# Pairwise interaction tower: weights stationary and the batch moving for 460 of 780 pairs, with the sum over partitions on TensorE in four column groups

### What is the reference?

```python
e = jnp.stack([tbl_0[ids[:, 0]], tbl_1[ids[:, 1]], ...], axis=1)          # (1024, 40, 64)
vi = x[:, i_idx, :]                                                        # i < j, all 780 pairs
vj = x[:, j_idx, :]
viW = jnp.einsum('bpd,pde->bpe', vi, W)
out = jnp.einsum('bpe,bpe->bp', viW, vj)
...
h = jnp.concatenate([z, dense_ctx], axis=1)                                # (1024, 796)
h = jnp.maximum(h @ W_top1 + b_top1, 0.0)                                  # 512
h = jnp.maximum(h @ W_top2 + b_top2, 0.0)                                  # 256
y = h @ W_top3
```

### Which lines change?

The batch is now done in three passes of 2, 2 and 4 tiles. 320 of the pairs (fields below 8, or below 16 for the last four stages, against the fields of the stage) stay as before, with the batch on the partitions ("rows"). For the other 460 the matrices are stationary, two at a time (64x128), and the transposed batch moves: the result has two pairs' 64 values on the 128 partitions and the batch along the columns ("fields"; "own" for the pair inside a stage). VectorE multiplies that with the transposed fields, which now all stay in SBUF for a pass, and TensorE sums over the partitions with a matrix of ones and zeros of 128x32, which puts a block's two sums into two rows of one of four 32-row column groups of a PSUM bank. ScalarE copies a full bank straight into the input of the first layer, so that these pairs need no transpose. VectorE reduces only the row pairs that GpSimd has halved, or that it sums alone; the TensorE folds are gone. The buffers, the quotas, the rehearsal's rules and the rows of the first layer's weights follow from that. Cut to its core:

```diff
-PASSES = ((0, 1), (1, 2), (2, 4), (4, 8))
+PASSES = ((0, 2), (2, 4), (4, 8))
 TURN_BANKS = 2
 TURN_SLOTS = 3
 PRODUCT_SLOTS = 10
-FOLDED = 16
 SCALAR_PAIRS = 4
-X_SLOTS = 3
-W_SLOTS = 4
+W_SLOTS = 3
+STAGED_SLOTS = 6
+FIELD_TILES = 6
+GROUP = 32
+LATER_BLOCK = 16
+RUN = 7
 UNITS_AHEAD = 2
-LAG = {"vector": 6, "tensor": 6}
-MLP_FROM, MLP_PACE = 8, 1.2
-GATHER_SLACK = 9000
-PACE = 1.55
-QUOTA = ({"scalar": 0.40, "tensor": 0.35, "gpsimd": 0.00, "vector": 0.25},
-         {"scalar": 0.50, "tensor": 0.17, "gpsimd": 0.23, "vector": 0.10},
-         {"scalar": 0.38, "tensor": 0.21, "gpsimd": 0.25, "vector": 0.16},
-         {"scalar": 0.44, "tensor": 0.05, "gpsimd": 0.40, "vector": 0.11})
-BACKLOG = {"scalar": 11200, "tensor": 7500, "gpsimd": 7500, "vector": 4800}
-HALVE_TWICE = 0.7
-def blocks(F, D):
-    width = BANK // D
-    found = []
-    for k in range(F // 2):
-        cuts = [*range(0, 2 * k, width), 2 * k]
-        found.append([(a, b) for a, b in zip(cuts, cuts[1:])])
-    return found
-def column_pairs(F, D):
-    found = []
-    for k, spans in enumerate(blocks(F, D)):
-        for a, b in spans:
-            found += [(i, 2 * k + g) for g in range(2) for i in range(a, b)]
-        found.append((2 * k, 2 * k + 1))
-    return found
+X_AHEAD = 5
+LAG = 10
+MLP_PACE = 1.0
+GATHER_SLACK = 6000
+PACE = 1.2
+QUOTA = ({"scalar": 0.88, "gpsimd": 0.10, "vector": 0.02},
+         {"scalar": 0.60, "gpsimd": 0.40, "vector": 0.00},
+         {"scalar": 0.69, "gpsimd": 0.31, "vector": 0.00})
+BACKLOG = {"scalar": 17920, "gpsimd": 4500, "vector": 8000}
+HALVE_TWICE = 2.0
...
+class Layout:
+    def __init__(self, F, D):
+        self.F, self.D = F, D
+        self.width = BANK // D
+        self.combos = [(k, b) for k in range(F // 2) for b in range(self.row_blocks(k))]
+        self.rows = len(self.combos) * 2 * self.width
+        self.row_tiles = -(-self.rows // P)
+        self.block_of = {}
+        for k in range(F // 2):
+            for m in range(self.first(k), k):
+                for g in range(2):
+                    self.block_of[k, m, g] = len(self.block_of)
+            if k % 2:
+                for g in range(2):
+                    self.block_of[k, k, g] = len(self.block_of)
+        self.per_tile = 4 * GROUP // 2
+        self.sum_tiles = -(-len(self.block_of) // self.per_tile)
+        self.tiles = self.row_tiles + self.sum_tiles
+        self.dense = self.rows - (self.row_tiles - 1) * P
+    def row_blocks(self, k):
+        return 0 if k < 4 else 1 if k < LATER_BLOCK else 2
+    def first(self, k):
+        return self.row_blocks(k) * self.width // 2
+    def width_of(self, k):
+        return 2 * k * self.D + (2 * self.D if k % 2 else 0)
+    def offset(self, k):
+        return sum(self.width_of(j) for j in range(k))
+    def place(self, q):
+        r = q % self.per_tile
+        return q // self.per_tile, r % 4, r // 4
+    def last_step(self, tile, group):
+        blocks = min(self.per_tile, len(self.block_of) - tile * self.per_tile)
+        return (blocks - 1 - group) // 4
...
+    def pair_rows(self):
+        found = {}
+        for n, (k, b) in enumerate(self.combos):
+            for g in range(2):
+                for j in range(self.width):
+                    c = n * 2 * self.width + g * self.width + j
+                    found[b * self.width + j, 2 * k + g] = c // P, c % P
+        for (k, m, g), q in self.block_of.items():
+            t, c, s = self.place(q)
+            for h in range(2):
+                if m < k:
+                    pair = 2 * m + h, 2 * k + g
+                elif g == h:
+                    pair = 2 * (k - 1 + g), 2 * (k - 1 + g) + 1
+                else:
+                    continue
+                found[pair] = self.row_tiles + t, GROUP * c + 2 * s + h
+        return found
...
+        self.cols = 2 * BANK if kind == "rows" else len(blocks) * wide
+        self.pairs = 16 if kind == "rows" else 0
+        self.how = "vector" if kind == "rows" else "tensor"
...
+    def stage_units(self, p, k):
+        layout = self.layout
+        wide = self.tiles_of(p) * P
+        step = max(1, BANK // wide)
+        rows = [Unit(p, k, "rows", tile=t, b=b) for b in range(layout.row_blocks(k)) for t in range(*PASSES[p])]
+        others = []
+        for m in range(layout.first(k), k, step):
+            ms = range(m, min(k, m + step))
+            others.append(Unit(p, k, "fields", m0=m, m1=ms[-1] + 1, wide=wide,
+                               blocks=[layout.block_of[k, j, g] for g in range(2) for j in ms]))
+        if k % 2:
+            others.append(Unit(p, k, "own", m0=k - 1, m1=k, wide=wide,
+                               blocks=[layout.block_of[k, k, g] for g in range(2)]))
+        at = [((j + 0.5) / len(rows), 0, unit) for j, unit in enumerate(rows)]
+        at += [((j + 0.5) / len(others), 1, unit) for j, unit in enumerate(others)]
+        return [unit for *_, unit in sorted(at, key=lambda e: e[:2])]
...
+            def fold():
+                f = sums_ready[0]
+                return run("cols", ("sum", f, 0), units[f].cols * 1.675 / 4 + 15, 200)
+            def unit():
+                return run("rows", ("unit", u), units[u].cols * 1.675 / 2 + 20, 200)
+            free = sum(map(slot_free, range(PRODUCT_SLOTS)))
+            if sums_ready and (mode[0] == "cols" or len(sums_ready) >= RUN or free <= 1
+                               or (not unit_ok and len(sums_ready) > 1) or u == len(units)):
+                return fold()
...
+        emb = sb("emb", [P, FIELD_TILES, FIELDS * D])
+        staged = sb("staged", [P, STAGED_SLOTS, NB, 2 * D])
         ident = sb("ident", [P, P])
-        w_sb = sb("w_sb", [P, W_SLOTS, (F - 1) * D])
-        xt = sb("xt", [P, X_SLOTS, WIDTH])
+        pick = sb("pick", [P, 2 * GROUP - 2])
+        w_sb = sb("w_sb", [P, W_SLOTS, F * D])
+        xt = sb("xt", [P, 2, F // 4 * BANK])
         prod = sb("prod", [P, PRODUCT_SLOTS, TURN_BANKS * BANK])
-        z = sb("z", [P, TILES, K1])
+        z = sb("z", [P, NB, layout.rows])
...
+        zacc = ps("zacc", [P, 2, BANK])
...
+                elif kind == "evac":
+                    p, b = divmod(n, layout.sum_tiles)
+                    wide = plan.tiles_of(p) * P
+                    c0 = PASSES[p][0] % NB * P
+                    act.wait_ge(folded, max(sum_count[u] for u in plan.in_bank[n]))
+                    if plan.half_of(p):
+                        act.wait_ge(mlp_acc, plan.last_h1 + 1)
+                    act.activation(zt[:, layout.row_tiles + b, c0:c0 + wide], zacc[:, n % 2, 0:wide],
+                                   ACT.Copy).then_inc(z_moved, 1)
...
+                    if unit.kind == "rows":
+                        while seen[p] < (unit.b + 1) * layout.width // 2:
+                            dve.wait_ge(gathered[p][seen[p]], 32 * plan.tiles_of(p))
+                            seen[p] += 1
                     dve.wait_ge(u_ready, n + 1)
                     if plan.slot_before[n] is not None:
                         wait_slot(dve, plan.slot_before[n])
-                    T, w = unit.tiles, (unit.i1 - unit.i0) * D
-                    e = emb[:, unit.tile:unit.tile + T, unit.i0 * D:unit.i1 * D]
-                    if unit.own:
-                        u_in = acc("unit", n)[:, 0, 0:T * w].rearrange("p (t c) -> p t c", t=T)
-                        v = product_of(n).rearrange("p (t c) -> p t c", t=T)
-                    elif T == 1:
-                        u_in = acc("unit", n)[:, :, 0:w]
+                    if unit.kind == "rows":
+                        u_in = acc("unit", n)[:, :, :]
                         v = product_of(n).rearrange("p (g c) -> p g c", g=2)
-                        e = e.broadcast_to([P, 2, w])
+                        e = emb[:, field_of(unit.tile), unit.b * BANK:(unit.b + 1) * BANK]
+                        e = e.unsqueeze(1).broadcast_to([P, 2, BANK])
+                    elif unit.kind == "own":
+                        u_in = acc("unit", n)[:, :, 0:wide]
+                        v = product_of(n).rearrange("p (g c) -> p g c", g=2)
+                        e = xt_of(p, unit.k - 1, unit.k + 1)
                     else:
-                        u_in = acc("unit", n)[:, :, 0:T * w].rearrange("p g (t c) -> p g t c", t=T)
-                        v = product_of(n).rearrange("p (t g c) -> p g t c", t=T, g=2)
-                        e = e.unsqueeze(1).broadcast_to([P, 2, T, w])
+                        M = unit.m1 - unit.m0
+                        u_in = acc("unit", n)[:, :, 0:M * wide]
+                        v = product_of(n).rearrange("p (g c) -> p g c", g=2)
+                        e = xt_of(p, unit.m0, unit.m1).rearrange("p m c -> p (m c)")
+                        e = e.unsqueeze(1).broadcast_to([P, 2, M * wide])
                     dve.tensor_tensor(v, u_in, e, ALU.mult).then_inc(prod_ready, 1)
...
+                    dst, w = acc(kind, n), w_sb[:, load % W_SLOTS, :]
```

(151 more changed lines are left out.)

345 lines of the change are left out of this document (192 added, 153 removed).

### What does the profiler show before the change?

How to read it: one execution, slowest core, us unless ns; L and a number is a source line. 1 busy time by engine, 2 the same in 40 slices (tenths; PEclk the granted TensorE clock), 3 DMA queues, 4 the chain that set the end, 5 groups by cost and what they waited for, 6 DMA issues and landing times.

```text
span 696.8 us, 13684 instructions
## 1 busy us (share of the span) xinstructions
PE 650.8 (93%) x3072; PEld 345.2 (50%) x3072; DVE 596.8 (86%) x805; ACT 639.8 (92%) x5095; POOL 531.7 (76%) x560
## 2 busy tenths in 40 slices
PE   3799999989999999999999989999999999889997
PEld 2455556445455544535465535554555553443454
DVE  1689988899989999999989999889999999999900
ACT  1479988999999999999999999999999999999972
POOL 6777777788888888888888889888898888654500
PEclk9999999999999999999999999999999999999999
DMA  4676516775154434321165232222202200000000
GB/s 115 171 224 214 173 42 174 235 244 169 34 156 142 135 121 142 105 78 28 25 184 153 62 97 64 69 70 77 81 12 82 88 14 13 6 2 1 0 0 1
DMA packets 25854, 66.27 MB, mean 95 GB/s; under 512 B 9488, under 2 KB 11664, under 8 KB 23725
## 3 DMA queue, kind: packets, MB, share of 16 engines
q1 hardware_dynamic: 15532, 54.89, 24.5%
q0 software_dynamic: 10240, 10.51, 7.5%
HBM read 65.37 MB, written 0.00 MB: 94 GB/s over the span
## 4 chain that ended last, share of the span: by engine, by line
PE 45%; POOL 11%; DVE 9%; issue 7%; ACT 5%; DMA 1%; DVEq 0%
PE uacc L723 26%; DVE prod L639 7%; PE uacc L767 7%; PE fold L739 7%; POOL prod L572 6%; POOL emb L561 5%; ACT prod L590 4%; DVE z L653 2%; PE uacc L772 2%; PE uacc L705 1%; DMA emb<-in_tbl,idx 1%; PE uacc L763 1%; PE uacc L777 1%; ACT emb L602 0%; PE uacc L758 0%
## 5 line engine op out<-in xcount | busy, mean ns | idle before, releaser
L590 ACT ACTIVATE prod<-prod 128x64 f32<-128x64 f32 x2484 | 593.8, 246 | 17.3 <-DVE prod L639 17.2
L639 DVE TENSOR_TENSOR prod<-uacc,emb 128x1024 f32<-128x1024 f32 (+5 forms) x485 | 468.7, 1008 | 56.8 <-PE uacc L723 46.4
L590 ACT ACTIVATION_READ_ACCUMULATOR prod<-prod 128x1 f32 x2484 | 478.5, 193 | 0.0
L723 PE MATMUL uacc<-w_sb,xt 64*128 64x512 f32 (+4 forms) x2080 | 428.3, 518 | 20.6 <-DVE prod L639 16.5
L561 POOL DMA_INDIRECT emb<-in_tbl,idx x320 | 303.3, 948 | 87.2 <-issue 74.5
L723 PEld LDWEIGHTS uacc<-w_sb,xt 64*128 64x128 f32 x2080 | 191.4, 188 | 208.8 <-DVE prod L639 95.2
L572 POOL TENSOR_TENSOR prod<-prod 128x512 f32<-128x512 f32 (+2 forms) x236 | 228.2, 971 | 40.9 <-DVE prod L639 30.3
L653 DVE TENSOR_REDUCE z<-prod 128x16 f32<-128x256 f32 (+6 forms) x256 | 132.1, 534 | 2.2 <-POOL prod L572 1.3
L739 PE MATMUL fold<-prod,ident 128*128 128x256 f32 (+3 forms) x496 | 129.4, 387 | 0.0
L739 PEld LDWEIGHTS fold<-prod,ident 128*128 128x128 f32 x496 | 82.3, 193 | 51.1 <-issue 36.1
L767 PE MATMUL uacc<-emb 128*128 128x256 f32 (+2 forms) x184 | 55.7, 441 | 0.0
(11 more groups left out here) (14 smaller groups left out, 32.8 us busy)
## 6 DMA issues: line engine op xcount, KB each, us to landing
emb<-in_tbl,idx POOLq DMA_INDIRECT x320, 2.5
w_sb<-in_weights SPq DMA_DIRECT2D x4, 1248.0 KB
w_sb<-in_weights SPq DMA_DIRECT2D x4, 1184.0 KB
w_sb<-in_weights SPq DMA_DIRECT2D x4, 1120.0 KB
w_sb<-in_weights SPq DMA_DIRECT2D x4, 1056.0 KB
w_sb<-in_weights SPq DMA_DIRECT2D x4, 992.0 KB
w_sb<-in_weights SPq DMA_DIRECT2D x4, 928.0 KB
w_sb<-in_weights SPq DMA_DIRECT2D x4, 864.0 KB
```

Of the source, the lines that this page charges most:

```text
L590: last = act.activation(pv[:, j * D:(j + 1) * D], pv[:, j * D:(j + 1) * D], ACT.Copy, accum_out=zv[:, j // unit.each, c:c + 1])
L639: dve.tensor_tensor(v, u_in, e, ALU.mult).then_inc(prod_ready, 1)
L723: last = pe.matmul(acc(kind, n)[:, 0 if unit.own else g, t * w:(t + 1) * w], xt[rows, s % X_SLOTS, b0:b0 + P], w_sb[rows, s % W_SLOTS, uni ...
```

### How long did it take before?

| | before |
|---|---|
| median of 3 runs | 699.83 us (698.47 to 700.39) |
| the profiled execution | 698.59 us, span 696.8 us |
| granted TensorE clock, mean | 0.995 |
| PE, busy | 650.8 us (93%) |
| PE, transposes of gathered rows (L705) | 33.5 us |
| PE, the three layers with their transposes (L758 to L777) | 84 us |
| ACT, busy | 639.8 us (92%) |
| DVE, busy | 596.8 us (86%) |
| POOL, busy | 531.7 us (76%) |

### What was expected?

The prediction took TensorE (PE) to set the pace: 336 us pairs, 101 sums, near 115 transposes and layers, 52 switches, about 604 us busy; plus 35 us idle gave 639. It predicted 637 us, range 600 to 685.

### What happened to the run time?

Change in run time: -6.5%.

The kernel after takes 656.01 us (median of 4 runs, 654.99 to 657.82), against 700.11 us before: a ratio of 0.935, 95% interval 0.9275 to 0.9427, or 44 us faster. The profiled execution took 657.82 us, with a span of 655.8 us. Some executions of the kernel before show a lower granted clock and take 710 us or more; they are left out of every ratio.

What follows compares the result with a forecast made beforehand.

Steps and rivals of the forecast that it cites:

- TensorE sets the pace: In the middle of the kernel before, TensorE, busy nine tenths or more of nearly every slice, was taken to set the time.
- The other engines' relief: ScalarE some 155 us fewer; VectorE about 500 us, from 597; both off the path.
- TensorE's work: TensorE's busy time over the whole kernel: about 604 us after the change, from 651.
- The columns of the pair matmuls and of the new sums: TensorE's pair columns, two at a time, 336 us; its new sums 101 us if four column groups overlap.
- Changes of kind: TensorE's switches between kinds of work: perhaps 180 after the change, at 0.29 us, 52 us.
- Transposes and layers: TensorE's transposes and layers stay near 115 us (33.5 and 84 before).
- The idling: TensorE's idle time: 46 us before, 35 us after with the start.
- The start: The first pass gathers two tiles per field, lengthening the slow start by about 10 us.
- Its waits for VectorE: TensorE's waits for VectorE get shorter as VectorE's load falls; no separate size given.
- The rival of the forecast: TensorE's new sums: column groups don't overlap, sums cost 403 us instead of 101, about 940 us; chance of slower 0.11.

### Why was the prediction right on the outcome and wrong on what held the kernel?

The prediction was 637 us, 600 to 685, with 0.87 on faster. The change measured 656 us, 44 us (6.5%) faster than 700.

**The main cause.** The kernel before was held by several engines side by side, GpSimd among them, and the change relieved all of them. Its four engines were filled nearly alike: TensorE 651 us busy of a span of 697, ScalarE 640, VectorE 597, and GpSimd 532 with 75 us of gaps between its gathers and only 30 us of waiting. The change takes work from all of them at once, 31, 155, 113 and 139 us. With half of TensorE's folds left out of the kernel before, TensorE was busy 28 us less and the kernel took 0.9886 of its time; with half of ScalarE's sums left out, 0.9966; with both, 0.9888; with a cut of VectorE's reductions added, 0.9938; with GpSimd's halvings cut alone by the same 139 us that the change saves, 1.0061. With all four cuts it took 0.9489. So neither GpSimd's relief alone nor the relief of the three others freed more than about 1%, and together they freed 5%. That last kernel and the one after are near each other in time (0.949 and 0.935) and in TensorE's busy time (615 and 619 us). Not shown is what each of TensorE, ScalarE and VectorE adds in that set, since no kernel had the other three cuts without theirs, and VectorE's work was never cut alone. The chains point to ScalarE: it had 5% of the chain before, 39% with the folds cut and 27% with GpSimd's halvings cut.

A second effect stands beside this. Where TensorE idled more, its granted clock fell: 0.975 with the first three cuts, 0.995 before. That hides at most 14 us of their gain (an estimate, 0.020 of 694 us), and even with it three cuts stay at 2.6%, half of what four gave at a clock of 0.985 to 0.992.

**"TensorE sets the pace" was the step that failed.** The forecast took the time as TensorE's busy time plus its idling. It was drawn from a busy share of 93% and from TensorE's 45% of the chain. ScalarE's 92% stood next to it, and the chain names one path only. With half of the folds left out, ScalarE went from 5% to 39% of the chain and nearly all of the 28 us saved became idling. The sum still came out near because the change relieved the others by more than it relieved TensorE: the forecast had counted on this for ScalarE and VectorE, and for GpSimd it was luck. The Trainium skill, in Perfetto Trace Analysis, section Identifying the Most-Contended Engine, takes the engine with the highest occupancy as the most contended one and says to optimize it first; TensorE's headroom it judges by its arithmetic rate and its weight loads, which were 50% busy here. By occupancy that engine was ScalarE with 92%, and half of its sums left out gave 0.3%. Neither TensorE's, ScalarE's nor GpSimd's relief alone gave more than 1.1%, so in this kernel the measurement asks for several at once.

**GpSimd was left out of the prediction altogether.** It is busy 76% by the profile's page, which looks like room. Its 0.3 us between gathers, 253 times, is not counted as busy, and its sums are on the way of VectorE's reductions. Three cuts without GpSimd's gave 0.9938; the fourth brought 0.9489. Had the change kept GpSimd's halvings, the forecast's reasoning would have said the same 637 us; no run tested that.

**The other engines' relief was right in size.** Forecast were 155 us less on ScalarE and VectorE at 500 us; measured, 155 us less and 484 us.

**TensorE's work was priced 15 us too low.** The forecast was 604 us busy, the measurement 619.3. Three parts of it moved, by 24, 5 and -13 us:

- The columns of the pair matmuls and of the new sums were forecast at 336 + 101 = 437 us, and they cost 461 us. A column costs 1.68 ns and not 1.64, which is 10 us. Four column groups do overlap, as the forecast asked: four matmuls of 512 columns take 1.06 us. But two alone take 1.05 us, and 16 of the 56 runs of sums in the last pass are a single unit, with two blocks. Counting the groups that stay empty, the fixed order has 70 times 512 and 132 times 256 column slots; at 1.68 ns that is 117 us, where full groups would be 103 us. That is 14 us more.
- Changes of kind were forecast as 180 at 0.29 us, 52 us. The order of matmuls in the trace has 323 (394 before). Pairs and sums together keep TensorE busy for 518 us, counted each time until the next kind starts; less the 461 us of columns that leaves 57 us, about 0.2 us for each change. So the count was too low, the price too high, and the product nearly right. The 0.29 us came from the length of one piece of work, whose end overlaps the start of the next.
- Transposes and layers were forecast at 115 us. In that count they were 114 us before and are 102 us after, 13 us less than forecast: the transposes of finished sums fell from 9 to 4 us, as the 460 pairs need none on their way into the layers, and this kind of work comes in 53 pieces where it came in 106.

The Trainium skill, in TensorE: Matmul & The Clock Gate, section Measured speedup vs the span model, has three column tiles with 512 columns run 2.38 times as fast. This trace agrees that column groups overlap: four of them did four matmuls in 1.06 us, where one pair of row halves, two matmuls, takes 1.02 us.

**The idling was forecast at 35 us and is 36.5 us, for the reasons given.** The start was to be 10 us longer: TensorE idles 24.3 us of the first 90 us, where it idled 15.3. Its waits for VectorE were to shrink: they are 5 us in total, where they were 25. What the forecast did not see is who holds TensorE now. In the first half that is in large part GpSimd, with its gathers of 1.25 us each and the halvings between them: it has 33% of the chain of waits of the kernel after, and 58% of its first 340 us. With half of the columns of the new sums left out, TensorE was busy 37 us less, the kernel took 639.7 us (one run), 16 us less, and GpSimd's share of the chain rose to 46%; with GpSimd's halvings cut as well, it took 626.8 us. In the last 100 us before the closing layers TensorE is busy without a gap. The windows of the kernel after (us; busy us and count of PE, PEld, DVE, ACT, POOL; granted clock, DMA share, GB/s):

```profile
180.00:340.00 160.00, 154.46 (x1231) 87.37 (x1230) 125.10 (x128) 108.97 (x829) 125.61 (x132) 1.00 0.39 116
340.00:520.00 180.00, 178.83 (x921) 73.73 (x920) 145.47 (x139) 136.10 (x1065) 112.72 (x118) 1.00 0.25 70
520.00:620.00 100.00, 100.00 (x464) 34.68 (x458) 80.97 (x77) 82.80 (x663) 18.04 (x18) 1.00 0.06 23
```

PE has 5.5 us of idling in the first of these stretches, 1.2 us in the second and none in the third, while GpSimd's load falls from 126 of 160 us to 18 of 100.

**The rival of the forecast, column groups that don't overlap and 940 us, did not come.** The fewer passes had no part in the gain: with three passes alone, the kernel before took 0.9987 of its time.

### What carries over to other kernels?

In a kernel whose work is shared out by quotas, the engine with the highest busy share is not the bound by itself: cut its work alone and look at the chain and the granted clock again before pricing a change by it. Count an engine's load as busy time plus the gaps between its issues; here that turned a 76% engine into one at 87%, and at 92% up to its last halving. In this case a change that relieved every engine was worth about what it took from the one that stays fullest (TensorE, 31 of the 41 us between the spans), and a matmul in column groups is only worth its share when its neighbours fill the other groups.

### What did the runs show of the hardware?

- Two float32 matmuls of 512 columns in two column groups take 1.05 us, four in four groups 1.06 us, eight 2.14 us.
- GpSimd's gathers are 0.94 us busy with 0.30 us between most of them; in the kernel before, 320 of them have 303 us of busy time and 84 us of gaps, 387 us of its queue, and the busy share of the profile's page leaves out the gaps, a fifth of that.
- One piece of PE shows 0.29 us above its columns in its length. Where a piece of another kind follows, the next start comes only about 0.1 us later (0.96 us against 0.86 us for 512 columns), and about 0.2 us later in the mean of the kernel after.
- With TensorE busy 0.87 us of 4 us, its granted clock was 0.53 in the 10 us that followed; busy 3.98 us of the same 4, it stayed at 1.00.
